# A new order of context products, transposes and outputs in a cross-attention phase on eight cores

### What does this kernel compute?

```
q = layernorm_heads(x @ Wq.T + bq) * scale          # 16 heads of 16
attn = where(mask, einsum('bihd,bjhd->bhij', q, k), -inf)
p = softmax(attn)
ctx = einsum('bhij,bjhd->bihd', p, v)
x = x + ctx @ Wo.T + bo
...
x_norm = x * rsqrt(mean(x * x) + 1e-5) * norm_w      # of layernorm(x)
sim = einsum('bthpd,hkpd->pbthk', x_norm @ wq, keys)
s1, i1 = top_k(sim[0], 16); s2, i2 = top_k(sim[1], 16)
```

### Which lines change?

On TensorE, context products and the next tile's transposes alternate by groups of four heads, a context group waits only for the copy of its own group, and an output product follows its transposes at once, ahead of the next context. On VectorE the mask addition is parted from the maximum (so that the addition of tile 3 stands ahead of result 0), the key search is cut otherwise, and each normalization follows its result. On ScalarE the table load for the third square root moves behind copies, and two copies of tile 2 ahead of `weigh(0)`.

```diff
@@ VectorE
                 last.then_inc(sc_used, 1)
+
+            def less_maximum(i):
+                u = i % 2
                 dve.wait_ge(sc_used, i + 1)
...
             softmax(0)
+            less_maximum(0)
             query_affine(3)
             softmax(1)
+            less_maximum(1)
             softmax(2)
+            less_maximum(2)
             context(0)
             copy_cT(0)
+            softmax(3)
             result(0)
             norm_result(0)
-            softmax(3)
+            less_maximum(3)
+
             context(1)
-
             dve.wait_ge(sim_copied, 2)
             nc.vector.memset(carrier[:, :], 0.0)
             then(best_keys(nc, top, sim))
             copy_cT(1)
-            positions_of_best(nc, top, topi, sim, range(8))
+            positions_of_best(nc, top, topi, sim, range(2))
+            positions_of_best(nc, top, topi, sim, range(2, 6))
             result(1)
+            norm_result(1)
+            positions_of_best(nc, top, topi, sim, range(6, 12))
             context(2)
-            positions_of_best(nc, top, topi, sim, range(8, 12))
-            norm_result(1)
+            positions_of_best(nc, top, topi, sim, range(12, 14))
             copy_cT(2)
-            then(positions_of_best(nc, top, topi, sim, range(12, GS)))
+            then(positions_of_best(nc, top, topi, sim, range(14, GS)))
+            result(2)
+            norm_result(2)
             then(next_keys(nc, top, sim))
-            result(2)
             context(3)
             then(positions_of_next(nc, top, topi, sim))
             copy_cT(3)
-            norm_result(2)
             then(pair_sums(nc, top, cand))
             result(3)
+            norm_result(3)
             then(best_sums(nc, cand, val))
-            norm_result(3)
@@ ScalarE
+            copy_pT(2, range(2))
             weigh(0)
-            copy_pT(2, range(2))
             exp(3)
-            nc.scalar.activation(spare[:, 3:4], w["eps2"][:, 0:1], ACT.Sqrt)
+            copy_pT(2, range(2, 3))
             for hf in range(2):
                 act.wait_ge(sim_ready, hf + 1)
                 nc.scalar.copy(sim[...], ps_s[:, hf, :]).then_inc(sim_copied, 1)
-            copy_pT(2, range(2, NG))
+            copy_pT(2, range(3, NG))
+            nc.scalar.activation(spare[:, 3:4], w["eps2"][:, 0:1], ACT.Sqrt)
             copy_pT(3, range(1))
@@ TensorE
-            def context(i):
+            def context(i, groups):
                 u = i % 2
-                pe.wait_ge(pT_copied, (i + 1) * NG)
-                if 1 <= i < QTILES - 1:
+                if 1 <= i < QTILES - 1 and 0 in groups:
                     pe.wait_ge(cx_ready, i)
-                for h in range(H):
+                for h in range(groups[0] * G, (groups[-1] + 1) * G):
+                    if h % G == 0:
+                        pe.wait_ge(pT_copied, i * NG + h // G + 1)
                     mm = nc.tensor.matmul(ctx_bank(i)[:, h * HV:(h + 1) * HV], pT[0:S2, u, h, :], v_sb[0:S2, h, :], start=True, stop=True)
-                mm.then_inc(av_ready, 1)
+                if NG - 1 in groups:
+                    mm.then_inc(av_ready, 1)
+
+            def by_turns(i, groups):
+                for g in groups:
+                    context(i, range(g, g + 1))
+                    transposes(i + 1, range(g, g + 1))
...
-            context(0)
-            transposes(1, range(NG))
+            by_turns(0, range(NG))
             out_t(0)
             scores(3)
             out(0)
-            context(1)
+            by_turns(1, range(2))
             norm_transposes(0)
-            transposes(2, range(2))
+            by_turns(1, range(2, 3))
             key_scores()
-            transposes(2, range(2, NG))
+            by_turns(1, range(3, NG))
             out_t(1)
-            context(2)
             out(1)
-            transposes(3, range(NG))
+            by_turns(2, range(NG))
             norm_transposes(1)
             out_t(2)
-            context(3)
             out(2)
+            context(3, range(NG))
+            norm_transposes(2)
             out_t(3)
-            norm_transposes(2)
             out(3)
             norm_transposes(3)
```

### Where does the old version spend its time?

How to read it: one execution, slowest core, us unless ns; L and a number is a source line. 1 busy time by engine, 2 the same in 40 slices (tenths; PEclk the granted TensorE clock), 3 DMA queues, 4 the chain that set the end, 5 groups by cost and what they waited for, 6 DMA issues and landing times. The chain is left out here.

```text
span 588.8 us, 11866 instructions; the slowest of 8 cores (578.5 to 588.8 us)
## 1 busy us (share of the span) xinstructions
PE 525.2 (89%) x4318; PEld 445.5 (76%) x4318; DVE 481.7 (82%) x1603; ACT 363.7 (62%) x682; POOL 147.1 (25%) x168
## 2 busy tenths in 40 slices
PE   1989999999999999999888998669399999789968
PEld 1467888878888788878667878449298899689866
DVE  4668888898889988897856746689999999998970
ACT  2348788878888788878624572034973972972630
POOL 3042333333333233324041000010170061071000
PEclk9999999999999999999988896569799999979969
DMA  6333222221211122148069100000000000000000
GB/s 168 104 82 63 42 40 42 40 38 33 40 37 36 35 41 40 33 106 248 29 214 339 58 1 2 0 1 2 1 4 1 2 12 2 1 12 2 2 11 9
DMA packets 19766, 29.05 MB, mean 49 GB/s; under 512 B 6396, under 2 KB 14332, under 8 KB 19324
## 3 DMA queue, kind: packets, MB, share of 16 engines
q1 hardware_dynamic: 19708, 28.30, 18.7%
HBM read 18.72 MB, written 1.05 MB: 34 GB/s over the span
## 5 line engine op out<-in xcount | busy, mean ns | idle before, releaser
L298 PE MATMUL b_ps_s<-g_trig_r,b_uv 128*128 128x512 f32 x384 | 112.1, 400 | 0.6 <-DVE g_room L607 0.6
L534 DVE CUSTOM_DVE_ANT_0 b_sx<-b_ps_s,b_odd 128x512 f32<-128x512 f32 x128 | 83.2, 687 | 27.9 <-ACT b_odd L427 26.3
L444 ACT CAST b_pT<-b_ps_t 128x512 fp32r<-128x512 f32 x128 | 68.8, 590 | 31.0 <-PE b_ps_t L309 30.8
L571 DVE TENSOR_TENSOR b_pT<-b_ps_t,b_pT 128x512 fp32r<-128x512 f32 x128 | 81.8, 680 | 1.7 <-ACT b_pT L444 1.7
L435 ACT ACTIVATE b_probs<-b_sx,b_nmax 128x1024 f32<-128x1024 f32 x64 | 73.9, 1155 | 11.3 <-DVE b_nmax L538 10.8
L298 PEld LDWEIGHTS b_ps_s<-g_trig_r,b_uv 128*128 128x128 f32 x384 | 67.6, 189 | 12.0 <-DVE g_room L607 1.0
L324 PE MATMUL b_ps_o<-b_pT,g_vr 128*128 128x512 f32 x256 | 69.6, 395 | 1.1 <-DVE b_pT L571 0.7
L309 PE MATMUL b_ps_t<-g_ident,b_probs 128*128 128x128 f32 x512 | 66.6, 273 | 3.3 <-ACT b_probs L435 3.1
L309 PEld LDWEIGHTS b_ps_t<-g_ident,b_probs 128*128 128x128 f32 x512 | 59.3, 141 | 13.4 <-ACT b_probs L435 5.8
L1563 PE MATMUL f_ps_h<-g_xrT,g_dn 128*128 128x128 f32 x512 | 59.1, 276 | 1.4 <-ACT g_room L1674 1.4
L1563 PEld LDWEIGHTS f_ps_h<-g_xrT,g_dn 128*128 128x128 f32 x512 | 57.9, 192 | 2.5 <-ACT g_room L1674 2.0
(11 more groups left out here) (234 smaller groups left out, 892.9 us busy)
## 6 DMA issues: line engine op xcount, KB each, us to landing
g_ks<-g_room SPq DMA_DIRECT2D x64, 64.0 KB, 2.4
g_dn<-in_f_dnT_dram SPq DMA_DIRECT2D x1, 4096.0 KB, 18.1
g_up<-in_f_up_dram SPq DMA_DIRECT2D x1, 4096.0 KB, 30.3
g_qv<-g_km SPq DMA_DIRECT2D x64, 32.0 KB
g_bench<-in_f_wqT_dram SPq DMA_DIRECT2D x1, 2048.0 KB, 10.6
a_x<-in_x_dram SPq DMA_DIRECT2D x4, 256.0 KB, 4.9
g_qu<-g_xrT SPq DMA_DIRECT2D x32, 32.0 KB, 2.0
g_qu<-g_x SPq DMA_DIRECT2D x32, 32.0 KB, 2.0
```

The lines of the kernel that those rows point to most:

```text
L298: nc.tensor.matmul(ps_s[:, s % 2, w, :], uv[:, u, pu, w, q], trig_r[:, pt, w, :], start=(n == 0), stop=False)
L444: nc.scalar.copy(pT[:, h % 2, 0, 4 * g:4 * g + 4, i * P:(i + 1) * P], ps_t[:, g, :].rearrange("p (j n) -> p j n", j=4)).then_inc(hi_done, 1)
L534: nc.vector.tensor_tensor_reduce(out=sx[:, s % 2, n * PAIRS:(n + 1) * PAIRS], in0=ps_s[:, s % 2, 0, :], in1=odd[:, s % 2, :], scale=1.0, s ...
L571: nc.vector.tensor_tensor(pT[:, h % 2, 1, at[0], at[1]], ps_t[:, g, :].rearrange("p (j n) -> p j n", j=4), pT[:, h % 2, 0, at[0], at[1]].b ...
```

### What were the times without the change?

| | |
|---|---|
| median of 3 runs | 588.44 us (588.4 to 591.73) |
| profiled execution | 590.6 us, its span on the slowest core 588.8 us |
| span of the eight cores | 578.5 to 588.8 us |
| granted TensorE clock, mean of a core | 0.933 to 0.947 |
| PE busy | 525.2 us (89%) |
| DVE busy | 481.7 us (82%) |
| ACT busy | 363.7 us (62%) |
| POOL busy | 147.1 us (25%) |

### Did it help?

New time over old: 1.0037, so close to no change.

The changed kernel took 592.27 us (median of 21 runs, 590.42 to 594.73), the kernel before 590.45 us (21 runs beside them). The ratio of the comparable runs is 1.0037, with a 95% interval of 1.0023 to 1.0051: slower by about 2 us. The forecast was 584.8 us with a range of 581.3 to 588.3.

The account below looks back on a forecast made before the run. TensorE was taken to set the pace from about 331 to 372 us, then a chain between TensorE and VectorE up to the expert stage. Sum: 588.4 - 1.0 (middle) - 2.0 (end) - 0.6 (clock) = 584.8 us, range 581.3 to 588.3.

Parts of the forecast that it names:

- Sixteen transposes took 3.77 us: After a context product: each group of four transposes waits for a copy; about 1.7 us of waiting can be hidden.
- TensorE will stand still for 2 to 3 us before output 1: Output product 1, straight behind its transposes: its copy queues on VectorE behind sixteen maxima, a new wait of 2 to 3 us.
- the middle: Context products by turns with transposes, up to output product 1: waiting hidden less new waits, net 1.0 us gained.
- The new order of the end: Output product 2 ahead of context 3: 2.9 us added, waits of 3.1 and 1.1 us removed; net 2.0 us gained.
- The mix: Wide transposes among narrow context products may hold the clock above 0.67 (360 to 370 us): 0.6 us gained.
- The way to the other side: Waits before output products 1 and 2 take 3 us each, contexts 2 and 3 at low clock: 591 us; no separate chance.

### Why was the prediction wrong?

The change forecast as a gain of 3.6 us (584.8 us) made the kernel slower by 0.37% (592.27 us against 590.45). The phase, from the first transpose of probabilities to the first product of the expert stage, took 59.9 us on a typical core, against 57.8 before. **Main cause:** the first output product that the change puts straight behind its own transposes has to wait 2.06 us, because VectorE runs sixteen maxima ahead of the copy that it needs. Right behind that wait TensorE's granted clock falls from 1.0 to 0.5 (2.4 to 1.2 GHz) and stays there for 37 us, past the end of the phase. On all sixteen cores of the two profiles of the changed kernel the fall came within 1.7 us after the wait. What follows on TensorE is nearly twice as long: a group of context product and transposes 2.48 us instead of 1.30. With the copy moved ahead of the maxima and nothing else altered, the wait was 0.52 us and the clock held through context 2, the phase fell from 59.9 to 56.0 us, and the kernel took 586.49 us where the changed kernel, run beside it, took 591.37 and the one before 588.57. With two groups of work put into the wait instead, the phase was 55.5 us and the kernel took 0.9954 (0.9920 to 0.9987) of the time before.

Point by point, with the phase cut at the transposes of a tile's context (`out_t`), which come four times:

- *Sixteen transposes took 3.77 us because they wait for copies, and about 1.7 us of waiting can go under the context products.* This reading was wrong. TensorE was busy without a gap in those rows, and the granted clock was 0.50; their 3.57 us up to the next row were 2.29 us at 1.0, with 0.23 us of waiting (measured with the new end alone on the kernel before, on the one core that kept its clock). The gain came, but by luck as to its cause: the stretch up to the second `out_t` shrank from 26.9 to 24.9 us because the clock stayed at 1.0. With the alternation alone taken out of the changed kernel the phase went from 59.9 to 65.5 us and the time to 1.0107 of before.
- *TensorE will stand still for 2 to 3 us before output 1, and the middle is 1.0 us gained in all.* The wait was seen and sized rightly at 2.06 us. The net of the middle is the first step that failed: 2.0 us gained up to the second `out_t` were followed by 3.2 us lost between the second and the third (11.1 to 14.3 us), a net of 1.2 us lost. The wait was priced at its own length; the runs showed more than as much again behind it, in work at half clock (four groups 9.9 us, against 5.9 with the copy moved ahead).
- *The new order of the end gains 2.0 us.* Right as an order: alone, on the kernel before, it shortened the phase from 57.8 to 56.0 us and took 0.9965 (0.9938 to 0.9992) of the time. Inside the full change it is the second step that failed, and the largest miss of the sum, 1.0 us lost: context 3 ran at half clock, 6.85 us instead of 4.05, and the end grew from 19.7 to 20.7 us. Removing the wait before output 1 gave none of this back (20.8 us), so it is not shown to come from that wait.
- *The mix will hold the clock higher, 0.6 us gained.* True in the first half, where the clock stayed at 1.0 from 322 to 339 us; before, it was at 0.50 for 6.8 us in that part. False in the second half, with the opposite sign: once at 0.5, the alternation did not bring the clock back although TensorE was busy throughout.
- *The way to the other side was named.* The prediction's own counter-case, contexts 2 and 3 wholly at the low clock after new waits and 591 us, is what came, though with waits of 2.06 and 0.52 us and not of 3 us each. It had no weight in the sum, and 591 us lies outside the stated range. The forecast also started from three runs of before at 588.4; over 21 runs it took 590.45 us.
- *The slowest core of before was not a typical one.* The sum was worked out on core 0, whose phase took 61.2 us, while six of the eight took 57.3 to 58.1. On core 0 context 2 was already almost wholly at the low clock (6.50 us) and context 3 for the most part (5.58 us), so the loss that the other cores could suffer was not visible in its rows. Against core 0 the 59.9 us of the changed kernel are 1.3 us gained.

The Trainium skill says in TensorE: Matmul & The Clock Gate, section What's actually happening, that the throttled state is the default and activity releases the throttle. The fall behind the wait agrees with that. Two measurements do not follow from it: 11.0 us of unbroken work, narrow products by turns with transposes, in which the clock stayed at 0.50, and, with two groups of work put into the wait, a fall at output product 1 on five of the eight cores with no wait ahead of it.

What stays open: after the wait was gone the clock still fell later, at output product 1 or ahead of the third `out_t`, and context 3 took 6.85 us in both repaired kernels. What would keep it up there was not tried. Open too is how much of the 0.37% lies outside the phase: both profiles of the changed kernel, and no other, had stretches of the expert stage at a granted clock of 0.81, and on the slowest core of the first the expert stage took 208.4 us, against 200.9 to 203.8 us before.

### What carries over to other kernels?

A wait of 2 us put into a stretch where TensorE was hardly idle can cost more than 2 us (here 1.5 us less waiting gave back 3.9 us): price it together with the work behind it at half clock, from rows that show that work at both levels. Before a long row is read as waiting, look at the busy time and the granted clock of its stretch. Before an instruction is moved up to stand directly behind the one that feeds it, look at what the other engine has queued ahead of the copy between them, and move that copy too. Compare all cores before reading the slowest: its rows may already contain the loss that the change would bring to the others.

### What did the runs show of the hardware that was not expected?

- Not all unbroken work brought the clock back. Through 6.6 us of solid context products (77 rows by 17 columns) it stayed at 0.5; solid transposes of 128 columns at 0.5 stood ahead of a rise to 1.0 after 3.0 us (360.9 to 363.9 us with the alternation undone; on the other seven cores too it rose behind the transposes). The Trainium skill, TensorE: Matmul & The Clock Gate, section Part 4: PE-mode transpose, holds that the full clock does not engage for transposes, as they do not count as busy in the same way; this trace differs, and the measurement decides here.
- The alternation with the products around it mostly kept the full clock when it had it (322 to 339 us at 1.0, core 4). Over the first 14 us of the phase the clock stayed at 1.0 on 28 of 32 cores in the four profiles with the alternation, and on 1 of 24 in the three without. It did not come back within 11 us of alternation at 0.50; where it was lost in the first half (core 3 of the changed kernel, 327.3 us), it came back at 334.1 us, behind score products of 308 columns.
- A third level of the granted clock, 0.81, appeared in the expert stage: in one profile for 15 us at a time on the four cores of the second die and for 4 to 5 us on the first, in another for some 60 us on two cores of the first die, and in no profile of the other kernels. The Trainium skill, TensorE: Matmul & The Clock Gate, section Seeing it yourself, describes a limiter at 13/16 of the clock that takes a whole die when three of its cores run dense products. The level agrees; that it takes the whole die does not, since cores 0 and 1 of that die had none of it in the second profile.
